# Moving R of the last 512 tokens from the projection stage into attention heads 12 to 15

### What does this kernel compute?

```python
def reference(x, ...):                       # x: 8 x 2048 x 2048
    xn = _layernorm(x)
    return x + attention(xn) + ffn(xn)

def attention(x):                            # 16 heads of 128, 4 heads of K and V
    q, k, v = x @ Wq.T, x @ Wk.T, x @ Wv.T
    q, k = _rope(_rms_norm(q, q_norm_w), _rms_norm(k, k_norm_w))
    Rq, Rk = x @ Wrq.T, x @ Wrk.T            # 12 heads of 32: "R"
    bias = einsum('bhsr,bhtr->bhst', Rq, Rk) # the first 4 heads are made symmetric
    bias = bias * graph_scale                # heads 12 to 15 have no bias
    scores = q @ k.T / sqrt(128) + bias      # causal
    return softmax(scores) @ v @ Wo.T

def ffn(x):                                  # float16 values, 2048 -> 8192 -> 2048
    return gelu(x @ W0.T + bias0) @ W1.T + bias1
```

### What does the change do?

The six groups for R of the last chunk leave the projection stage. Their 96 matmuls run in heads 12 to 15, 24 in each, at the places where earlier heads have V, with banks 1 and 3. Their six weight blocks are loaded a second time, into slots that K, V and the queries have left, and GpSimd's order of loads is changed for it. The first query moves ahead of the last sum of squares of K. V's weight lies in slots 7 and 8 (in the region `ex`), 0 and 1; the first two of its four parts are loaded behind the tables of K's third and fourth chunk. In the diff, the loop of K and R is not shown at its old place, and `query` is unchanged.

```diff
@@ -23,6 +23,7 @@
 WBS = 4
 LAG = 3
+V_SLOT = (7, 8, 0, 1)
 NY = 3
...
@@ -51,7 +52,7 @@
 
 
-    load, held, done = [0] * (WBS + 3), [None] * (WBS + 3), {}
+    load, held, done = [0] * (WBS + 5), [None] * (WBS + 5), {}
     plan = {}
...
@@ -64,12 +65,19 @@
         use(("k", g), g)
     for i in range(4):
-        use(("v", i), i)
+        use(("v", i), V_SLOT[i])
     held[5], held[6] = ("r", 4), ("r", 5)
...
         use(("q", n), WBS + n % 3)
     ring = 0
+    use(("x", 0), 2)
     for n in range(NN + 2):
+        if n == H - 2:
+            use(("x", 1), 5)
+            use(("x", 2), 1)
+            use(("x", 3), 6)
+            use(("x", 4), 2)
+            use(("x", 5), 4)
         if H <= n + 2 < NN:
...
@@ -274,7 +283,10 @@
     def slot_at(slot):
 
-        return WB_O + slot * 2048 if slot < WBS else AT_O + (12288, 8192, 10240)[slot - WBS]
+        if slot >= WBS + 3:
+            return ex[:, (slot - WBS - 3) * 2048:(slot - WBS - 2) * 2048]
+        o = WB_O + slot * 2048 if slot < WBS else AT_O + (12288, 8192, 10240)[slot - WBS]
+        return ar[:, o:o + 2048]
 
...
@@ -382,6 +394,12 @@
         return ps[tt % 4] if tt < 4 else ps[1 + tt % 2 * 2]
 
+    def late_bank(i):
+
+        return ps[1 + i % 2 * 2]
+
+    LATE_DONE = {25: 0, 26: 1, 27: 2, 29: 3, 30: 4, 31: 5}
+
     def z_at(n):
...
@@ -492,10 +510,10 @@
             return s_kr, 30 + n
         if stage == "r":
-            return s_kr, 35 + n
+            return s_kr, 25 + n
         if stage == "v":
             return s_vmm, 16
-        return {"q": s_qmm, "o": s_omm}[stage], n
+        return {"q": s_qmm, "o": s_omm, "x": s_xmm}[stage], n
 
...
@@ -516,9 +534,11 @@
         for c in range(2):
             e.dma_start(d_xsp[c, :, :], xnT[:, c * NEC * 512:(c + 1) * NEC * 512]).then_inc(s_xsp, 16)
-        e.wait_ge(s_rev, 24)
+        e.wait_ge(s_rev, 18)
         for n in range(NN):
             h = n % H
+            if n == 3 * H:
+                e.wait_ge(s_rev, 24)
             if h < SYM:
...
@@ -878,6 +898,16 @@
         evict_xn(3)
         e.wait_ge(s_gs, 1)
+
+        def evict_r(i, c, bank):
+
+            ro = (RSQ_O if i < 3 else RSK_O) + i % 3 * S + c * 512
+            if i in (1, 2):
+                e.activation(ar[:, ro:ro + 512], bank, AF.Copy).then_inc(s_rev, 1)
+            else:
+                gcol = {0: 4, 3: 5}.get(i, i - 3)
+                e.activation(ar[:, ro:ro + 512], bank, AF.Identity, scale=gsS[:, gcol:gcol + 1]).then_inc(s_rev, 1)
+
         for c in range(NSC):
...
@@ -903,16 +933,15 @@
                     e.activation(krs[:, n % 2 * 512:(n % 2 + 1) * 512], klnb, AF.Exp,
                                  scale=cstS[:, C_NEGH:C_NEGH + 1]).then_inc(s_krs, 1)
-                if s >= 4:
-                    i = s - 4
+                if s >= 4 and c < 3:
                     e.wait_ge(s_kr, 10 * c + s + 1)
-                    ro = (RSQ_O if i < 3 else RSK_O) + i % 3 * S + c * 512
-                    if i in (1, 2):
-                        e.activation(ar[:, ro:ro + 512], ps[(10 * c + s) % 4][:, :], AF.Copy).then_inc(s_rev, 1)
-                    else:
-                        gcol = {0: 4, 3: 5}.get(i, i - 3)
-                        e.activation(ar[:, ro:ro + 512], ps[(10 * c + s) % 4][:, :], AF.Identity,
-                                     scale=gsS[:, gcol:gcol + 1]).then_inc(s_rev, 1)
+                    evict_r(s - 4, c, ps[(10 * c + s) % 4])
+
+        def late_r(i):
+
+            e.wait_ge(s_xmm, i + 1)
+            evict_r(i, 3, late_bank(i))
+
         def evict_v(tt):
...
@@ -1026,6 +1055,8 @@
                 if k == max(len(cut) - 2, 1) and u >= LAG:
                     evict_av(u - LAG)
+                if k == 1 and u in LATE_DONE:
+                    late_r(LATE_DONE[u])
                 pc += 1
...
@@ -1065,9 +1096,7 @@
                 return
             c, s = (G - 4) // 10, (G - 4) % 10
-            if G - 4 >= 40:
-                e.wait_ge(s_vev, G - 43)
-            elif s < 4:
+            if s < 4:
                 e.wait_ge(s_kraw, 4 * c + s + 1)
...
@@ -1082,50 +1111,6 @@
                                      identhS[:, :])
                 mm.then_inc(s_xtr, 1)
...
-        def value(tt, lo=0, hi=NEC):
-            if tt < 4:
-                bank_free(40 + tt)
-            elif lo == 0:
-                e.wait_ge(s_vev, tt - 1)
-            if tt == 0:
-                for i in range(4):
-                    e.wait_ge(s_wload[i], plan[("v", i)].load)
-            for ec in range(lo, hi):
-                vo = WB_O + ec // 4 * 2048 + ec % 4 * 512
-                mm = e.matmul(v_bank(tt), xnT[:, xn(ec, tt * 128):xn(ec, tt * 128) + 128],
-                              ar[:, vo:vo + 512], start=(ec == 0), stop=(ec == NEC - 1))
-            if hi == NEC:
-                mm.then_inc(s_vmm, 1)
 
...
@@ -1140,6 +1125,68 @@
             if hi == NEC:
                 mm.then_inc(s_qmm, 1)
+
+        for t in range(4):
+            transpose_xn(t)
+        for c in range(NSC):
+            for half in range(2):
+                e.wait_ge(s_xev[half], 4 * (c + 1))
+            for s in range(10):
+                G = 10 * c + s
+                if c == 0 and s < 4:
+                    e.wait_ge(s_wload[s], 16)
+                elif c == 0:
+                    e.wait_ge(s_rload[s - 4], 16)
+                wo = WB_O + s * 2048 if s < 4 else AT_O + (s - 4) * 2048
+                if c < 3 or s < 4:
+                    bank_free(G)
+                    for ec in range(NEC):
+                        mm = e.matmul(ps[G % 4][:, :], ar[:, wo + ec * 128:wo + (ec + 1) * 128],
+                                      xnT[:, xn(ec, c * 512):xn(ec, c * 512) + 512],
+                                      start=(ec == 0), stop=(ec == NEC - 1))
+                    mm.then_inc(s_kr, 1)
+                elif s == 5:
+                    query(0)
+                if 2 <= s <= 5:
+                    n = 4 * c + s - 2
+                    qs = KQSQ_O + n % 3 * 512
+                    e.wait_ge(s_kqs, n + 1)
+                    if n:
+                        e.wait_ge(s_kln, n)
+                    e.matmul(ps[4], onesmS[:, :], ar[:, qs:qs + 512],
+                             start=True, stop=True).then_inc(s_kdm, 1)
+                if c < NSC - 1 and s - 2 in LN_SLOT:
+                    transpose_xn(4 * (c + 1) + LN_SLOT[s - 2])
+
+        def value(tt, lo=0, hi=NEC):
+            if tt < 4:
+                e.wait_ge(s_kraw, (15, 16, 13, 14)[tt])
+            elif lo == 0:
+                e.wait_ge(s_vev, tt - 1)
+            for ec in range(lo, hi):
+                if tt == 0 and ec % 4 == 0:
+                    e.wait_ge(s_wload[V_SLOT[ec // 4]], plan[("v", ec // 4)].load)
+                mm = e.matmul(v_bank(tt), xnT[:, xn(ec, tt * 128):xn(ec, tt * 128) + 128],
+                              slot_at(V_SLOT[ec // 4])[:, ec % 4 * 512:ec % 4 * 512 + 512],
+                              start=(ec == 0), stop=(ec == NEC - 1))
+            if hi == NEC:
+                mm.then_inc(s_vmm, 1)
+
+        def late_r(at):
+
+            for j in range(at, at + 12):
+                i, ec = j // 16, j % 16
+                u = plan[("x", i)]
+                if ec == 0:
+                    e.wait_ge(s_wload[u.slot], u.load)
+                    if i < 2:
+                        e.wait_ge(s_vev, NT - 1 + i)
+                    else:
+                        e.wait_ge(s_rev, 17 + i)
+                mm = e.matmul(late_bank(i), wb(u, ec), xnT[:, xn(ec, 1536):xn(ec, 1536) + 512],
+                              start=(ec == 0), stop=(ec == NEC - 1))
+                if ec == NEC - 1:
+                    mm.then_inc(s_xmm, 1)
 
...
@@ -1272,7 +1319,6 @@
             mm.then_inc(s_prod, 1)
 
-        query(0)
         value(0)
...
@@ -1303,6 +1350,8 @@
                 if n < NT - 4 and (pr, k) in ((0, 1), (1, 0)):
                     value(n + 4, 8 * pr, 8 * pr + 8)
+                if NT - 4 <= n < NT and (pr, k) in ((0, 1), (1, 0)):
+                    late_r(24 * (n - NT + 4) + 12 * pr)
                 if n + 2 < NN and (pr, k) == (0, half):
...
@@ -1336,6 +1385,8 @@
             elif key[0] == "k":
                 src = d_wk[key[1], :, :, :]
+            elif key[0] == "x":
+                src = (d_wrq if key[1] < 3 else d_wrk)[key[1] % 3, :, :, :]
             else:
...
@@ -1343,7 +1394,7 @@
             if key == ("o", NN - 17):
                 e.wait_ge(s_sc, first_piece[120])
-            e.dma_start(ar[:, slot_at(u.slot):slot_at(u.slot) + 2048], src).then_inc(s_wload[u.slot], 16)
+            e.dma_start(slot_at(u.slot), src).then_inc(s_wload[u.slot], 16)
 
...
@@ -1412,7 +1463,9 @@
             e.wait_ge(s_kT, 4 * (i - 1))
             tables(i)
-        for k in range(4, 8):
+            if i < 4:
+                load(i + 2)
+        for k in range(6, 8):
             load(k)
...
@@ -1428,6 +1481,8 @@
 
             h = n % H
+            if n == 3 * H + SYM:
```

(50 more changed lines are left out.)

### What did one profiled run look like?

The page is one execution under the profiler, slowest core; times in us unless marked ns, Lnnn a source line. Parts: engine busy times, 40 slices in busy tenths (PEclk is TensorE's granted clock), DMA queues, the critical chain, the costliest instruction groups (busy, mean ns, idle before and its releaser), DMA issues.

```text
span 2890.4 us, 48918 instructions; the slowest of 8 cores (2870.5 to 2890.4 us)
## 1 busy us (share of the span) xinstructions
PE 2737.1 (95%) x15152; PEld 1366.5 (47%) x15152; DVE 1966.1 (68%) x3402; ACT 1157.2 (40%) x2090; POOL 682.9 (24%) x966
## 2 busy tenths in 40 slices
PE   5999989999998999889999999999999999999999
PEld 2444445555555555534444444444444444444444
DVE  5644556677787777717767677676877776677776
ACT  4546678887788888712102112022021021120220
POOL 1001112123322222223430220311334302203112
PEclk9999999999999999999999999999999999999999
DMA  9452335543442233398944444547999544444467
GB/s 199 125 122 51 68 55 95 90 84 69 69 76 50 50 57 56 60 159 158 174 90 87 83 91 82 92 87 150 166 175 178 93 88 86 87 84 90 87 106 156
DMA packets 96585, 290.66 MB, mean 101 GB/s; under 512 B 13136, under 2 KB 24400, under 8 KB 93776
## 3 DMA queue, kind: packets, MB, share of 16 engines
q0 software_dynamic: 62688, 219.18, 44.1%
q1 hardware_dynamic: 32064, 68.17, 9.3%
q10 hardware_dynamic: 1584, 0.18, 0.0%
HBM read 467.85 MB, written 29.36 MB: 172 GB/s over the span
## 4 chain that ended last, share of the span: by engine, by line
PE 80%; ACT 5%; DMA 5%; DVE 4%; issue 4%; POOL 0%; ACTq 0%; DVEq 0%; SPq 0%; POOLq 0%
PE sc L1271 24%; PE ps L1271 24%; PE ps L1139 8%; PE ps L1166 4%; PE sc L1100 4%; PE ps L1227 3%; PE sc L1189 3%; PE ps L1210 3%; PE sc L1196 2%; DMA ex<-y1sp 2%; PE sc L1166 2%; PE sc L1125 1%; DVE statS L725 1%; DMA xnT<-w 1%; ACT ar L1013 1%
## 5 line engine op out<-in xcount | busy, mean ns | idle before, releaser
L1271 PE MATMUL sc<-ar,xnT 128*128 128x512 f16 (+1 forms) x2560 | 572.9, 383 | 13.2 <-DVE ar L797 5.3
L1271 PE MATMUL ps<-ar,xnT 128*128 128x512 f16 (+1 forms) x2560 | 563.3, 379 | 1.9 <-DVE tmp L810 1.4
L725 DVE TENSOR_REDUCE statS<-sc 128x1 f32<-128x1024 f32 (+7 forms) x384 | 350.0, 912 | 247.7 <-PE sc L1196 190.3
L786 DVE TENSOR_TENSOR xnT<-xnT 128x1024 bf16<-128x1024 bf16 x640 | 471.1, 737 | 69.3 <-DMA xnT<-w 58.8
L1271 PEld LDWEIGHTS sc<-ar,xnT 128*128 128x128 bf16 x2560 | 251.5, 99 | 324.5 <-issue 30.0
L1271 PEld LDWEIGHTS ps<-ar,xnT 128*128 128x128 bf16 x2560 | 250.2, 98 | 304.7 <-issue 3.3
L1364 POOL DMA_DIRECT2D xnT<-w x256 | 139.1, 546 | 590.9 <-PE sc L1271 310.3
L1189 PE MATMUL sc<-ar 128*128 128x512 bf16 (+3 forms) x640 | 213.0, 349 | 45.2 <-ACT ar L1013 37.2
L1139 PE MATMUL ps<-xnT,ar 128*128 128x512 f16 x1024 | 242.4, 386 | 10.1 <-ACT tmp L960 10.1
L1271 PE MATMUL ps<-xnT 128*128 128x512 f16 x1024 | 227.9, 381 | 5.3 <-ACT tmp L1049 5.3
L1271 PE MATMUL sc<-xnT 128*128 128x512 f16 x1024 | 226.2, 379 | 3.7 <-ACT tmp L1049 3.7
(11 more groups left out here) (127 smaller groups left out, 3693.5 us busy)
## 6 DMA issues: line engine op xcount, KB each, us to landing
xnT<-w POOLq DMA_DIRECT2D x256, 512.0 KB, 7.0
ar<-wq POOLq DMA_DIRECT2D x64, 512.0 KB, 5.4
ar<-wo POOLq DMA_DIRECT2D x64, 512.0 KB, 5.5
ar<-x SPq DMA_DIRECT2D x16, 1024.0 KB, 8.4
ar<-xT SPq DMA_DIRECT2D x48, 256.0 KB, 9.8
outT<-ar SPq DMA_DIRECT2D x48, 256.0 KB, 8.1
y1sp<-tmp POOLq DMA_DIRECT2D x64, 128.0 KB, 5.6
ex<-y1sp SPq DMA_DIRECT2D x64, 128.0 KB, 10.6
```

The costliest lines, as they stand in the source:

```text
L725: e.tensor_reduce(stat(u, 2 * r + (a > 0)), scb[pc % 2][:, 0:b - a], axis=AX.X, op=ALU.max, negate=True).then_inc(s_max, 1)
L786: e.tensor_tensor(wsum(i), wblk(U, x), wblk(U, y), op).then_inc(s_ws, 1)
L1271: mm = e.matmul(corner(U, bank), left[:, k * 128:(k + 1) * 128], x, start=(k == 0 and not adds), stop=(k == 7), skip_group_check=adds)
```

### What were the times without the change?

| What | Value |
|---|---|
| Time, median of 3 runs | 2890.11 us (2883.05 to 3364.85) |
| The profiled execution | 2891.91 us |
| Its span, slowest core | 2890.4 us |
| TensorE matmul busy | 2737.1 us, 95% |
| VectorE busy | 1966.1 us, 68% |
| ScalarE busy | 1157.2 us, 40% |
| GpSimd busy | 682.9 us, 24% |
| Share of TensorE in the chain that ended last | 80% |

### What was predicted before the run?

TensorE was taken to bound the end of the projection stage; -21.2 + 2.9 - 1 + 1 = -18.3 us from 2890 gave 2872 us, range 2862 to 2883.

### What happened to the run time?

Run time went down by 0.71%.

The changed kernel took 2869.47 us in the median of 13 runs (2862.39 us the lowest), the kernel before 2893.09 us beside it. The ratio is 0.9929, with a 95% interval from 0.9905 to 0.9952: 20 us or 0.7% faster, and between 14 and 27 us. Seven of the 26 executions, of both kernels, took 3083.78 us or more; the ratio and its interval leave them out, and so are not the quotient of the two medians. The profiled execution took 2872.89 us; its slowest core spans 2870.6 us.

What follows compares the result with a forecast made beforehand.

Steps and rivals of the forecast that it cites:

- The front: Before the first query: 96 R matmuls leave the path, 21.2 us less; K's third sum of squares waits about 1 us.
- It still fits: Before the first scores: K's rotation ends some 3 us earlier, scores start 20 us earlier; rotation and bias-row copies stay in time.
- Heads 12 to 15: These heads have room for the moved R matmuls: 11.3 us a head, 45.2 us for four, so 2.9 us given back.
- The clock: A full TensorE in heads 12 to 15 should keep its clock, shortening head 16 by perhaps 1 us.
- The named way to a slower end: GpSimd's queue, waiting for late R blocks, brings weights late: some 7 us in each of four heads, making 2900 us.

### Why was the prediction right or wrong?

**The main cause.** The change takes six groups of 16 matmuls (called late R here) out of a stretch in which TensorE had no idle time, and puts them into four heads, 12 to 15, in which TensorE was 70% busy at a clock of 0.85. The first query starts 20.5 us earlier (mean of the cores), and the four heads grow by 3.7 us, from 42.96 to 46.69 us. With late R left out these heads took 43.03 us, so 3.7 us is all that 96 matmuls, or 20.7 us of TensorE time at 0.216 us each, cost there. Two things made room (means of the cores, from the traces of both kernels): TensorE's idle time in these heads fell from 13.0 to 2.8 us, and its busy time grew by 14.0 us instead of 20.7, as the work that was there before ran at the full clock instead of 0.85 of it. So 10.2 us went into idle time, 6.8 us were given back by the clock, and 3.7 us are left. With late R computed twice they took 67.28 us, so the second copy cost 20.6 us, and the whole kernel took 1.0014 of the time before: the heads had room for one copy and are full with it.

**The front: right.** The prediction took 21.2 us off for the six groups and added 1 us of wait for the third sum of squares of K, which lost the projection ahead of it. That wait is 1.35 us in the timeline, and the first query starts 20.5 us earlier, against 20.2 by the sum.

**"It still fits" at the front: missed by 1.3 us.** The prediction argued that K's rotation and the bias rows would be done in time, and so let the time from the start of the first query to the start of head 0 stay as it was. It grew from 22.61 to 23.95 us. K's rotation was in time. What the prediction had not looked at is V's weight, whose last part is now read some 15 us after its load is issued, and took up to 16.5 us to land. Six of eight cores waited 0.46 to 1.83 us for it, 0.9 us on the mean of all; another 0.2 us is the last sum of squares of K, which moved behind the first query, and the rest is not assigned. With the two 2 MB stores of the normalised input (the spills) issued later, the same loads landed in at most 9.1 us, no core waited for them, and this time was 23.11 us: the spills made the loads slow. That agrees with the Trainium skill, page "DMA: Bandwidth & Descriptors", section "Issuing engines are not separate DMA queues", which says that transfers of the scalar, sync and gpsimd engines run on the same 16 DMA engines and interleave; here the stores come from SyncE's queue and the loads from GpSimd's, and a 512 KB load took up to 16.5 us beside the stores and at most 9.1 us without them.

**Heads 12 to 15: the mechanism right in three heads, a wait in head 15 overlooked; 0.8 us in the sum.** From the heads that compute V the prediction priced each of the four at 11.3 us, 45.2 us in all. Measured were 10.74, 10.74, 10.90 and 14.32 us, 46.7 us. The first three were overpriced by 0.4 to 0.6 us. They have no idle time, where a head with V has 0.16 to 0.27 us; the rest of the difference is not assigned. Head 15 was underpriced by 3 us, since the prediction took it for like the others. At its end the next head's scores write the bank (one of the buffers that matmuls write) that the last late R block must leave, and ScalarE had that block's eviction behind an exponential, so TensorE waited 2.71 us on every core. With this one eviction put ahead of the exponential the wait fell to 0.70 us, and the head's mean from 14.32 to 12.78 us. The errors have opposite signs and leave 1.5 us over the four heads. The growth misses by less, 0.8 us (3.7 against 2.9), as the prediction read 42.3 us for these heads before from one core, where the mean of the cores was 42.96. That it misses by no more is in part luck.

**The clock: right in heads 12 to 14, in part luck in head 16.** The prediction let a full TensorE keep its clock and took 1 us off head 16. The stretch of heads 12 to 15 went from a granted clock of 0.85 to 1.00, and head 16 from 13.01 to 11.99 us. But head 16 had the full clock on four cores only, and 0.87 to 0.91 on the others; it took 12.66 us with late R left out, so 0.35 us of difference came without late R; and head 17 went the other way, from 13.46 to 14.13 us. The two heads together gained 0.35 us. In the kernel before, the stretch of heads 12 to 15 is a mix of 2.4 and 1.2 GHz; each head has two idle spells, of 0.92 and 2.27 us on the slowest core, and the 16 matmuls of its query took 4.92 us in head 14 in place of 3.6. The Trainium skill, page "TensorE: Matmul & The Clock Gate", section "What's actually happening", says that "the default state is throttled, and activity releases the throttle"; the trace agrees: heads filled with late R ran at 1.00, and with late R left out the clock there was 0.83 again.

**V's loads: needed, and worth nothing by themselves.** The change also loads the first two of the four parts of V's weight early, and the prediction gave that no term. With only V's loads changed and R left in its place, the time from the first query to head 0 was 22.61 us, as before, and the ratio 1.0036 (1.0001 to 1.0071). With R moved and V's loads left as before, TensorE waited for V's parts one after another and fell to half clock, this time was 33.17 us, and the ratio was 0.9977 (0.9963 to 0.9992). So the early half of V's weight keeps 9 us of the gain by the stages.

**The named way to a slower end didn't come.** GpSimd's queue might have brought the weights of late R and of the next queries late. In the changed kernel TensorE waits for no weight in heads 12 to 16 on any core, and the chain through heads 12 to 14 is TensorE alone. But there is little to spare: with ScalarE's eviction of the last late R block put ahead of the exponential, and the wait in head 15 thus 2 us shorter, four of the eight cores waited 0.93 to 1.72 us for the weight of the next query.

**The sum.** Predicted were 18.3 us and 2872 us; measured were 20 us (14 to 27) and 2869.5 us. Up to the feed-forward stage the profiles show 16.5 us: 20.5 less at the front, 1.3 more to head 0, 0.1 less in heads 0 to 11, 3.7 more in heads 12 to 15, and 1.0 less in head 16, while head 17 and what follows it cancel. The feed-forward stage was 4.5 us shorter in the profile after. Its code is the same, and it scattered from 1572.8 to 1582.5 us (means of the cores) over the eight kernels profiled; a kernel with R unmoved had 1578.5 us there. So this part is not assigned to the change, and the interval of the times can't tell 16.5 from 20 us. That the forecast comes so close to 20 us is in part luck: by the stages it was 1.8 us too high, and the feed-forward stage covered that.

### What carries over to other kernels?

Work can be hidden in a stage up to the idle time of the engine that does it, and here a lowered clock gave room besides, since the engine rose to full clock once it was full. Read the idle time and the granted clock from the stage's own rows, and price what exceeds both at the full rate. A part taken out of a full stretch brings everything behind it forward, so list what was ready just because it had that time, and check each one, the weights too, against its time to landing while large stores are under way. At the edge where the filled heads meet other work, look at who must give back the banks, and where that step stands in its engine's order; when a wait is taken away there, look for the one that stood just behind it.

### What was not expected of the hardware?

- The slowest of four 512 KB loads took 14.7 to 16.5 us to land beside two 2 MB stores from another queue, and 7.6 to 9.1 us without them.
- Short waits cost more than their length. With V's weight loaded as before, TensorE waited 2.35, 1.84 and 1.64 us with four matmuls between each; the granted clock was 0.50 from 192 to 202 us, and four matmuls took 1.76 to 1.87 us instead of 1.03. The waits were 6.5 us on the mean of the cores, and the time from the first query to head 0 was 9.2 us longer than in the changed kernel.
- The idle heads at the low clock were hardly shorter than the same heads at full clock with 24 more matmuls each: heads 13 and 14 took 11.01 and 10.69 us before, and 10.74 and 10.90 us after.
